# B and C convolved by TensorE, the first ramp and the gates moved, output halves on their own semaphores

## The diff under test

The B/C tile is convolved on TensorE by nine matmuls with diagonal tap matrices (`taps_bc`), which are loaded for every image into the room of z, beside the padded B/C image. The order of the projections is 0, 1, B/C, 2, z. The two output halves have a semaphore each, and the copies that start the sum of the next image a third one of their own (`drained_sum`); the second copy moves behind the first projection of the next body. The gate logits are taken ahead of the last output sum, and the gates are spread and the time steps made between taps. GpSimd makes the first ramp ahead of waiting for the first transposes, and TensorE sums the exponents of chunk 1 after the outputs of chunk 0. Left out of the diff are the bookkeeping of the semaphores' counts and the copies into the B/C image's new place.

```diff
+PROJECTIONS = (0, 1, G, 2, 4, 5, 6)
...
-    for k, (m, n) in enumerate((m, n) for m in range(CONV_TILES + G) for n in range(HALVES)):
+    for k, (m, n) in enumerate((m, n) for m in PROJECTIONS for n in range(HALVES)):
         add(("proj", m, n), k % 3, "act")
         if (m, n) == (1, HALVES - 1):
             add(("dt",), 3, "dve")
+        if (m, n) == (2, HALVES - 1):
+            add(("bc",), 3, "act")
     add(("ends",), 2, "act")
     for c in range(CH + 1):
         if c < CH:
             add(("xt", c), 0, "dve")
             add(("decay", c), 1, "act")
             add(("c4", c), 5, "act")
-            for g in range(G):
+            for g in range(G if c != 1 else 0):
                 add(("d", c, g), (3, 6, 7)[g], "act")
             add(("cb", c), 4, "dve")
         if c > 0:
             add(("y", c - 1), 2, "dve")
+        for g in range(G if c == 1 else 0):
...
-            add(("t2t", n, b), (3, 0, 1, 2)[2 * n + b], "act")
+            add(("t2t", n, b), 2 * n + b, "sum")
...
+        taps_bc = z_t[:, 1:3, :].rearrange("p m t -> p (m t)")[:, 0:9 * P].rearrange("p (t m) -> p t m", t=9)
+        pad_bc = z_t[:, 1:3, :].rearrange("p m t -> p (m t)")[:, 9 * P:9 * P + (IMG // 2 + 2) * PITCH + 2]
...
+        gates_ps = front_ps[0:32, 3, 256:256 + P]
...
+            def load_taps():
+                sp.dma_start(taps_bc, ins["taps_bc"]).then_inc(S["taps_in"], 16)
...
+                sp.wait_ge(S["filled"], full(it, ("t2", CH - 1)))
+                load_taps()
...
             def store(nx, n):
 
                 sp.wait_ge(S["ot_copied"], prev(nx, "ot_copied", n + 1))
                 sp.dma_start(out[bass.ds(nx - 1, 1), 0:P, half(n)].rearrange("a c t -> (a c) t"),
-                             acc[:, 0, half(n)]).then_inc(S["out_sent"], 16)
+                             acc[:, 0, half(n)]).then_inc(S[f"out_sent_{n}"], 16)
                 sp.dma_start(out[bass.ds(nx - 1, 1), P:C_MODEL, half(n)].rearrange("a c t -> (a c) t"),
-                             acc[P - REST:P, 1, half(n)]).then_inc(S["out_sent"], 16)
+                             acc[P - REST:P, 1, half(n)]).then_inc(S[f"out_sent_{n}"], 16)
...
-                if experts:
-                    spread_gates(it)
                 dve.wait_ge(S["pad_zero"], at(it, "pad_zero", 1))
-                for m in range(CONV_TILES):
+                for m in range(G):
                     dve.wait_ge(reader(("proj", m, 1)), read(it, ("proj", m, 1)))
-                    rows = IMG if m < G else IMG // 2
-                    conv_sum = (xs[:, m] if m < G else bc_t).rearrange("p (a b) -> p a b", a=rows)
+                    conv_sum = xs[:, m].rearrange("p (a b) -> p a b", a=IMG)
                     for t in range(9):
-                        win = window(m, t // 3, t % 3, rows)
+                        win = window(m, t // 3, t % 3)
                         w = conv_w[:, m, t:t + 1]
                         if t == 0:
                             last = v.tensor_scalar(conv_sum, win, w, None, ALU.mult)
...
                             last = v.scalar_tensor_tensor(conv_sum, win, w, conv_sum, ALU.mult, ALU.add)
                         if t < 8:
                             link(last)
+                        if experts and (m, t) == (0, 3):
+                            spread_gates(it)
+                        if (m, t) == (1, 2):
+                            time_steps(1)
+                        if (m, t) == (2, 1):
+                            time_steps(2)
+                        if (m, t) == (2, 6):
+                            time_steps(3)
                     last.then_inc(S["conv_done"], 1)
-                    if m > 0:
-                        time_steps(m)
                     if experts and m == 1:
                         add_outputs(it, 0)
...
-                if experts:
-                    add_outputs(it, 7)
...
                 v.tensor_tensor(lgt, lgt, col.unsqueeze(2).to_broadcast([P, CH, EXPERTS]), ALU.subtract).then_inc(S["gate_in"], 1)
+                if experts:
+                    add_outputs(it, 7)
...
-                pool.wait_ge(S["filled"], full(it, ("xt", 0))).then_inc(passed, 1)
-                p.memset(state_bd[:], 0.0).then_inc(S["sbd_ready"], 1)
                 pool.wait_ge(S["da_ready"], at(it, "da_ready", 1)).then_inc(passed, 1)
                 pool.wait_ge(S["da_split"], at(it, "da_split", 1)).then_inc(passed, 1)
                 repeat_da(0)
                 if experts:
                     pool.wait_ge(S["h_used"], prev(it, "h_used", 2 * HT)).then_inc(passed, 1)
                 make_ramp(0)
+                pool.wait_ge(S["filled"], full(it, ("xt", 0))).then_inc(passed, 1)
+                p.memset(state_bd[:], 0.0).then_inc(S["sbd_ready"], 1)
...
+            def start_sum(it, n):
+
+                act.wait_ge(S[f"out_sent_{n}"], at(it, f"out_sent_{n}", 0))
+                for b in range(2):
+                    act.wait_ge(S["filled"], full(it, ("t2t", n, b)))
+                    scale = {} if b == 0 else {"scale": strict[:, REST - 1:REST]}
+                    s.activation(acc[:, b, half(n)], bank(("t2t", n, b)), ACT.Copy, **scale).then_inc(S["drained_sum"], 1)
...
                 def silu(m):
-                    act.wait_ge(S["conv_done"], at(it, "conv_done", m + 1))
+                    if m < G:
+                        act.wait_ge(S["conv_done"], at(it, "conv_done", m + 1))
+                    else:
+                        act.wait_ge(S["drained_act"], read(it, ("bc",)))
                     x = xs[:, m] if m < G else bc_t
...
                 projected(0)
+                if experts:
+                    start_sum(it - 1, 1)
                 for u in first[:3]:
...
+                projected(G)
                 act.wait_ge(S["conv_done"], at(it, "conv_done", 1))
                 projected(2)
-                for u in second[:3]:
-                    gelu(it, u)
-                act.wait_ge(S["conv_done"], at(it, "conv_done", 2))
-                projected(3)
                 act.wait_ge(S["dt_neg"], at(it, "dt_neg", 1))
                 s.activation(dt_tmp[:, 1], dt_tmp[:, 0], ACT.Exp).then_inc(S["dt_exp"], 1)
-                for u in second[3:]:
+                out_of(("bc",), bc_t, bank(("bc",)))
+                for u in second[:4]:
+                    gelu(it, u)
+                act.wait_ge(S["dt_one"], at(it, "dt_one", 1))
+                s.activation(dt_tmp[:, 3], dt_tmp[:, 2], ACT.Ln).then_inc(S["dt_log"], 1)
+                for u in second[4:]:
                     gelu(it, u)
                 if experts:
                     gate_row(it, 1)
                 silu(0)
                 silu(1)
-                for m in range(4, CONV_TILES + G):
-                    projected(m)
-                act.wait_ge(S["dt_one"], at(it, "dt_one", 1))
-                s.activation(dt_tmp[:, 3], dt_tmp[:, 2], ACT.Ln).then_inc(S["dt_log"], 1)
+                silu(G)
+                projected(4)
                 silu(2)
-                silu(3)
-
+                projected(5)
+                projected(6)
                 out_of(("ends",), w_dt, bank(("ends",))[:, 0:CH * NH].rearrange("p (c h) -> p c h", c=CH), ACT.Exp)
                 for c in range(CH):
                     out_of(("decay", c), decays[:, c % 2], bank(("decay", c))[:, 0:D_INNER], ACT.Exp)
...
-                def start_sum(n):
-
-                    act.wait_ge(S["out_sent"], prev(it, "out_sent", 64))
-                    out_of(("t2t", n, 0), acc[:, 0, half(n)], bank(("t2t", n, 0)))
-                    out_of(("t2t", n, 1), acc[:, 1, half(n)], bank(("t2t", n, 1)), scale=strict[:, REST - 1:REST])
-
+                start_sum(it, 0)
                 act.wait_ge(S["gate_in"], at(it, "gate_in", 1))
                 s.activation(gt[:, 1], gt[:, 0], ACT.Exp).then_inc(S["gate_exp"], 1)
-                start_sum(0)
-                start_sum(1)
 
             gn_root(0)
...
-                pe.wait_ge(S["drained_act"], prev(nx, "drained_act", RANK[("t2t", HALVES - 1, 1)] + 1))
-                nc.tensor.transpose(front_ps[0:32, 2, 0:P], gates[:].rearrange("p c e -> p (c e)"), ident[:]).then_inc(S["gt_filled"], 1)
+                pe.wait_ge(S["drained_sum"], prev(nx, "drained_sum", RANK[("t2t", HALVES - 1, 1)] + 1))
+                nc.tensor.transpose(gates_ps, gates[:].rearrange("p c e -> p (c e)"), ident[:]).then_inc(S["gt_filled"], 1)
...
-                for m in range(CONV_TILES + G):
+                for m in PROJECTIONS:
                     col = m * P if m < CONV_TILES else W_Z + (m - CONV_TILES) * P
                     for n in range(HALVES):
-                        if experts and (m, n) == (1, 0):
-                            pe.wait_ge(S["gt_step"], prev(it, "gt_step", 2))
                         pe.wait_ge(reader(before(("proj", m, n))), freed(it, ("proj", m, n)))
                         five(bank(("proj", m, n)), lambda w: w_in[:, w, col:col + P],
```

(81 more changed lines are left out.)

## What the kernel has to compute

```python
zxbcdt = useq @ in_proj_w.T                       # 192 -> z 384, x 384, B 32, C 32, dt 12
dt = softplus(zxbcdt[..., D_INNER + CONV_DIM:] + dt_bias)
xBC = depthwise_conv3x3(xBC.reshape(B, H, W, 448), conv_w, 'SAME') + conv_b
xBC = silu(xBC)                                   # x, Bm, Cm of the chunked scan
...
dA_cs = cumsum(dt * A)                            # in chunks of 128 tokens
Lmat = exp(dA_cs[i] - dA_cs[j])                   # causal, per head
y = chunk_scan(x, dt, A, Bm, Cm) + D * x
...
t = t + attention(layernorm(t))
t = t + sum_e masked[e] * (gelu(layernorm(t) @ w1[e] + b1[e]) @ w2[e] + b2[e])
```

## Baseline

| | |
|---|---|
| median of 3 runs | 6664.43 us (6661.04 to 6672.59) |
| profiled execution | 6668.53 us, span 6666.8 us |
| TensorE busy / VectorE / ScalarE / GpSimd | 86% / 63% / 52% / 25% |
| mean granted TensorE clock | 0.921 of full speed |
| stretch 3275 to 3296: TensorE / VectorE / ScalarE busy | 13.14 / 12.62 / 8.43 us |
| 3296 to 3316 | 18.36 / 19.56 / 8.71 us |
| 3316 to 3336 | 14.78 / 19.58 / 7.32 us |
| 3336 to 3360 | 18.67 / 19.54 / 20.04 us |

### One profiled run, no edit

The page is one execution under the profiler, slowest core; times in us unless marked ns, Lnnn a source line. Parts: engine busy times, 40 slices in busy tenths (PEclk is TensorE's granted clock), DMA queues, the critical chain, the costliest instruction groups (busy, mean ns, idle before and its releaser), DMA issues.

```text
span 6666.8 us, 103057 instructions
## 1 busy us (share of the span) xinstructions
PE 5731.0 (86%) x32848; PEld 3953.3 (59%) x32848; DVE 4192.4 (63%) x8213; ACT 3486.8 (52%) x6098; POOL 1634.7 (25%) x1268
## 2 busy tenths in 40 slices
PE   4788989888898888988889898898988889889899
PEld 3456556665656666565565666665656565666656
DVE  6566576665766657576665766657666576666652
ACT  2335555555555555555555455565555555555554
POOL 1013132231312213132231322313222131321314
PEclk8779989999898998989999899898989989899999
DMA  1000000000000000000000000000000000000000
GB/s 56 6 9 8 9 8 3 11 8 12 6 3 11 8 11 6 3 12 8 11 8 9 5 7 11 8 9 8 3 11 8 12 6 3 11 8 11 6 3 8
DMA packets 22844, 61.11 MB, mean 9 GB/s; under 512 B 4752, under 2 KB 5776, under 8 KB 22288
## 3 DMA queue, kind: packets, MB, share of 16 engines
q1 hardware_dynamic: 22288, 54.11, 2.8%
HBM read 41.52 MB, written 12.58 MB: 8 GB/s over the span
## 4 chain that ended last, share of the span: by engine, by line
PE 59%; DVE 17%; issue 10%; ACT 10%; POOL 2%; DMA 1%; ACTq 0%; SPq 0%; DVEq 0%; POOLq 0%
PE h_ps L1196 10%; PE front_ps L1196 8%; PE front_ps L1461 6%; DVE xs L665 6%; PE front_ps L1271 4%; PE front_ps L1445 4%; PE h_ps L1432 3%; PE front_ps L1474 3%; PE front_ps L1352 3%; PE front_ps L1355 2%; PE front_ps L1392 2%; PE y_ps L1233 2%; PE y_ps L1229 2%; PE y_ps L1234 2%; PE y_ps L1231 2%
## 5 line engine op out<-in xcount | busy, mean ns | idle before, releaser
L900 POOL TENSOR_TENSOR h_lo<-h_raw,h_hi 128x512 fp32r<-128x512 f32 x768 | 1082.2, 1414 | 4020.6 <-ACT h_hi L984 4020.6
L1196 PE MATMUL h_ps<-ffn_in,w 128*128 128x512 f32 x3840 | 1092.5, 419 | 85.0 <-ACT h_hi L984 48.5
L983 ACT ACTIVATE h_raw<-h_ps,b 128x512 f32<-128x512 f32 x768 | 529.0, 689 | 938.6 <-PE y_ps L1234 646.4
L1196 PEld LDWEIGHTS h_ps<-ffn_in,w 128*128 128x128 f32 x3840 | 728.1, 198 | 292.6 <-ACT h_hi L984 77.8
L1003 ACT ACTIVATE probs<-front_ps 128x512 f32<-128x512 f32 (+3 forms) x1152 | 506.1, 489 | 621.4 <-PE front_ps L1448 377.2
L783 DVE TENSOR_REDUCE mx<-h_ps 128x1 f32<-128x512 f32 (+1 forms) x960 | 494.3, 554 | 425.8 <-PE h_ps L1432 265.6
L665 DVE SCALAR_TENSOR_TENSOR xs<-x_pad,conv_w,xs 128x1024 f32<-128x1024 f32 (+1 forms) x512 | 714.7, 1396 | 18.2
L984 ACT ACTIVATE h_hi<-h_ps,b 128x512 fp32r<-128x512 f32 x768 | 523.8, 682 | 0.0
L1461 PE MATMUL front_ps<-probs,ones 128*32 128x512 f32 (+3 forms) x2304 | 509.8, 521 | 0.0
L1461 PE MATMUL front_ps<-probs,v_tok 128*32 128x512 f32 (+3 forms) x2304 | 509.8, 521 | 0.0
L1445 PEld LDWEIGHTS front_ps<-q_t,k_t 98*128 98x128 f32 x1152 | 223.3, 202 | 417.0 <-ACT probs L1003 254.7
(11 more groups left out here) (237 smaller groups left out, 11326.7 us busy)
## 6 DMA issues: line engine op xcount, KB each, us to landing
x_res<-x_tokens_dram SPq DMA_DIRECT2D x16, 768.0 KB, 4.2
x_raw<-x_dram SPq DMA_DIRECT2D x16, 512.0 KB, 4.0
x_raw<-x_dram SPq DMA_DIRECT2D x32, 256.0 KB, 5.0
out_dram<-acc SPq DMA_DIRECT2D x32, 256.0 KB, 2.3
group_mean<-group_mean_dram SPq DMA_DIRECT2D x16, 256.0 KB, 5.2
out_dram<-acc SPq DMA_DIRECT2D x32, 128.0 KB, 2.8
w_raw<-w_dram SPq DMA_DIRECT2D x4, 768.0 KB, 4.7
w_raw<-w_dram SPq DMA_DIRECT2D x4, 576.0 KB, 3.8
```

The lines of the kernel that those rows point to most:

```text
L900: p.tensor_tensor(h_lo[:, u % 2, :], h_raw[:, u % 2, :], h_hi[:, u % 2, :].bitcast(F32), ALU.subtract).then_inc(S["h_lo_ready"], 1)
L983: s.activation(h_raw[:, u % 2, :], up_ps(u), ACT.Gelu, bias=b1[:, col:col + 1])
L1196: last = mm(dst, l, r, start=start and i == 0, stop=stop and i == 4)
```

## Timing with the edit

Run time went down by 1.9%.

| | before | after |
|---|---|---|
| median of 4 runs | 6665.86 us | 6540.27 us (6523.69 to 6548.11) |
| ratio | | 0.9813, 95% interval 0.980 to 0.9826 |
| span of the profiled execution, mean granted clock | 6666.8 us, 0.921 | 6536.2 us, 0.937 |
| TensorE / VectorE / ScalarE busy | 5731.0 / 4192.4 / 3486.8 us | 5786.9 / 4045.0 / 3479.3 us |
| from one image's last low part to the next's, mean of 15 | 403.3 us | 395.2 us |

The last row is (6124.2 - 74.6) / 15 and (6004.2 - 76.6) / 15, from the first and the last start of the instruction that finishes x_hat (L555 before, L573 after). The kernel is 1.9% faster, 8.1 us for each of these 15 steps.

The account below looks back on a forecast made before the run. VectorE was taken to bound the stretch from x_hat to the first exponent sums. Its 18 us saved per image, limited by TensorE to about 10, gave 150 us over fifteen images: 6510 us, range 6440 to 6590.

Parts of the forecast that it names:

- VectorE bounds the stage and is relieved of 8 us of taps an image: Between x_hat and the first exponent sums VectorE was the limit; removing nine half-size B/C taps saves about 8 us.
- the time step and the ramp are worth 3 us: Ahead of the exponent sums, the 2.9 us late time step and 3.08 us first ramp both fall under the taps.
- the projection starts at 3284 and the taps at 3290, 6 to 7 us earlier: At the image's start, no wait for the output store: projection from 3291.1 to about 3284, taps from 3296.9 to about 3290.
- nine float32 matmuls, 6 to 11 us, likeliest 8: B/C work added on TensorE, 512 columns each, 630 ns read for one; part of it inside a 4.9 us wait.
- TensorE can't be through before about 3350, so 10 us are left: Per image VectorE alone would end 18 us earlier; TensorE's 58 us old and 8 new work from 3284 leave about 10.
- The other side: TensorE already bounds the stage, pays 8 us each, earlier start lost at store or gates: about 6730 us; slower given 0.05.

## Afterwards

### Why the prediction was right, and which terms were mis-sized

The forecast was 6510 us, 6440 to 6590, faster with a chance of 0.92; the kernel took 6540.3 us, against 6665.9 before. About 10 us an image had been reckoned and 8.1 came.

**The main cause of the gain.** The change lets TensorE go from the input projections straight into the exponent sums of the state-space layer, because what these need (the time step da, and GpSimd's first ramp made from it) is ready while VectorE still has taps to do. In the traces four waits of TensorE went from 236 us to 6 (for a sum that VectorE adds between taps 89.1, for the output store 59.2, for da 50.4, for the gate logits to be read 37.5), for 123.7 us of B/C matmuls put on it, and the time that TensorE was granted half clock fell from 1053 to 820 us of the whole execution. The first exponent sums come 10.6 us earlier at the mean. With nothing but the end of the time step put back (ScalarE's logarithm behind the last z copy, and VectorE's few operations on it behind the taps) the kernel took 6677.1 us: the whole gain of 125.6 us was gone, and 11 us more. With the ramp alone put back behind the first transposes it took 6648.8 us. Neither moves any work from one engine to another. So this order is a condition of all the gain, though not by lateness alone: with only the end of the time step put back, the sums still came 6.9 us earlier than before the change, and a chunk loop with 14.1 us at half clock took 5.4 us more than before the change. Taking back the separate stores loses 50 us (6590.6 us with both copies waiting for both stores), and taking B/C off TensorE 71 us (6611.6 us with the taps back on VectorE). These losses add up to more than the gain. Each part was taken out of a kernel in which the others stood, and each loss holds a longer chunk loop (52.9 to 56.1 us, for 51.5) that goes with more of it at half clock.

**Step: VectorE bounds the stage and is relieved of 8 us of taps an image.** VectorE was on the path: from x_hat to the first exponent sums 28.6% of the chain ran through its taps, more than through any other line, and after the change none of it does. The relief is true of its work (4192.4 us busy before, 4045.0 after, 9.2 for each of 16 images), but not of the time. With the taps back on VectorE the first exponent sums came only 1.2 us later; with the taps on VectorE and the matmuls kept beside them, 2.9 us later. The full loss of 71 us is 4.5 us an image. And with the small work in its old places VectorE finished its taps early and then stood still for 16.44 us, waiting for ScalarE's logarithm, in a kernel that took 6759.7 us.

**Step: the time step and the ramp are worth 3 us.** This term was mis-sized. The forecast took the 3.08 us of the ramp and let the wait for da, 2.94 us, fall with it. The ramp alone put back moved the exponent sums by 2.2 us and cost 6.8 us an image (6648.8 us). The late time step alone moved the exponent sums by 3.7 us, near the forecast, but the time by 136.9 / 16 = 8.6 us an image. The difference is in the chunk loop that follows: there it took 56.1 us at the mean, and 51.5 in the changed kernel, with the same matmuls. Of the loop 14.1 us were at half clock at the mean, and 2.7 in the changed kernel; half clock, 0.5 in the rows, is the lower of the two levels, 1.2 GHz, and 1.00 is 2.4 GHz. The forecast had no term for the clock at all.

**Step: the projection starts at 3284 and the taps at 3290, 6 to 7 us earlier.** The mechanism was right, the size was not: TensorE began 4.9 us earlier relative to the image's x_hat and VectorE 4.4. The store no longer held them; TensorE stood 2.53 us and VectorE 2.89 us in what the profile calls issue, at the head of the loop body, where neither waited for another engine. In the kernel before TensorE waited for the store at this place, and no such gap shows. The Trainium skill, "Runtime: NRT & Kernel Launch", section "Instruction fetch mechanics", says that a taken branch to code outside the prefetched window has to fetch it first. Both gaps stand where the body begins anew, which would fit; no run here took the loop away.

**Step: nine float32 matmuls, 6 to 11 us, likeliest 8.** They took 7.73 us, but the reading under the estimate was wrong, and that it fits is in part luck. The 630 ns taken for a float32 matmul of 512 columns were the mean of a record, and each such matmul leaves two records: nine matmuls show as 18, whose starts lie 0.43 us apart, so one costs 0.86 us. Nine times 0.63 would have been 5.7 us. Made twice, they cost 133 us, 8.3 for each of 16 images: the full price, since TensorE bounds the stage now. The forecast also meant to hide a part of them in a wait of 4.9 us for the sum that VectorE adds between taps. That wait, the largest of TensorE before with 89.1 us in all, is gone in the changed kernel and in every kernel with a part undone (12.5 us are left with the taps back on VectorE). The new order of projections and expert units is the likely reason; all of them keep it, so no run prices it.

**Step: TensorE can't be through before about 3350, so 10 us are left.** This bound made the forecast right. In the image followed above the first exponent sums moved from 83.9 to 71.3 us behind x_hat, which is 3352 on the forecast's scale, and the image took 10.6 us less. Over the 14 images between the first and the last they came 10.6 us earlier at the mean, but the step fell by only 7.9. The chunk loop grew from 50.7 to 51.5 us, as five of the 14 had half-clock stretches in it: 50.4 us at 1.00 in one image and 54.7 us at 0.91 in another, both with 415 matmuls. The rest of the image, which the forecast held constant, grew from 271.7 to 273.6 us: 27.6 us of it were at half clock before, 32.9 after, and the three changed images with 27 us there took the 271.2 to 271.6 us of before.

**The other side.** The rival was that TensorE bounds the stage already and would pay for B/C while the earlier start was lost, 6730 us. With stores, ramp and small work put back and B/C left on TensorE, the kernel took 6802.2 us, 2.0% over the kernel before, so B/C on TensorE without the order around it does lose. Only a part of it is the mechanism of the rival: the first exponent sums came 2.1 us later than before the change, and 4.9 us more were in the chunk loop behind them, which had 12.2 us at half clock instead of 4.8. It didn't come about because the change brought the order along.

**What stays open.** How B/C's 71 us divide between VectorE's taps and the clock isn't settled: with both engines doing the work (6616.8 us) the chunk loop got 1.9 of its 2.7 us back (54.2, then 52.4 us) and the stage ahead of it lost 1.7. In the kernel with B/C's matmuls and all else put back, these also wait for a bank until the time step's first part is read (64.7 us in all), so its 6802.2 us aren't the price of the matmuls alone. The new order of projections and expert units, the earlier gate logits and the later sums of chunk 1 stand in every kernel that was run, so their share isn't known. And why the clock falls inside some chunk loops and not in others of the same kernel is open: in one image TensorE stood still for 6.32 us 15 us ahead of a loop at full clock, in another for 4.00 us ahead of a loop at 0.91.

### What to carry to other kernels

Before moving work between engines, look at what the next dense stretch waits for last, and make that small item early, amid long work: here a logarithm of 0.28 us with the four small operations behind it, made late, took back the whole gain. Here moving work to the busiest engine paid only once that engine no longer waited at the stage's end; doubling the moved work is a quick way to see whether its new engine charges the full price. And a wait of 3 us ahead of a dense stretch of matmuls may cost more than 3 us: read the granted clock of the stretch behind it, image by image.

### What the runs showed of the hardware that had not been expected

A chunk loop of 415 matmuls took 50.4 us at a granted clock of 1.00 and 54.7 us at 0.91, in one execution of one kernel, with the same instructions in it. In the kernel with the taps back on VectorE one image of the 14 in between had its loop at full clock and took 396.3 us, where 11 took 402.7 or 402.8: 6.5 us for the same instructions, 4.4 of them in the loop. The Trainium skill, "TensorE: Matmul & The Clock Gate", section "Part 1: The HAM clock gate (the "warmup" mystery)", says that the throttled state is the default and activity releases it. The traces agree as far as the stretch ahead of the loop goes: with TensorE busy 4.38 of 10 us the clock was 0.56, with 9.84 of 10 it was 1.00. Yet the falls inside the loop came with the same work in it, and in the changed kernel the 10 us ahead of each loop were at 1.00. Where the stretch lies counts too: the kernel before lost only 0.3 us there (50.7 us) with half clock in the loop's first 5 us, and the stretches that cost 1.5 to 4.4 us in the changed kernel lay between 5 and 21 us in.

Small moves showed in the time with two to three times their size: the ramp 2.2 us late cost 6.8 us an image, the time step 3.7 us late cost 8.6; 3.2 and 4.6 us of this are a longer chunk loop.
